# Centring matmuls of the next layer at the attention's end, with identity matmuls, a new order of the last exponents and one bias row

## The diff under test

The four centring matmuls move from the start of the second block to the end of the first, behind the matmuls that make its result, into other accumulator banks, and ten identity matmuls follow them. In the second block `fold` keeps only its one-column matmuls, with five identity matmuls ahead of them. ScalarE copies the products there as before, now with no semaphore of its own. The last four exponent steps are issued in a row, and the weighted sum of the last block but one comes after them, with `start_y(0)` between the two last weighted sums. The value bias is multiplied by the output weights once at step 4, copied to the SBUF by VectorE, and added by GpSimd to the output bias row, so that `start_y` has one matmul instead of two.

```diff
@@ -25,6 +25,7 @@
 QUAD = P // GH
 PARTS = 3
 SCORE_ROWS = PARTS * HD0
+FOLD = (0, 2, 5, 4)
 MAX_ROWS = 3
 STACK_ROWS = SCORE_ROWS + MAX_ROWS
 
@@ -189,7 +190,8 @@
     nc, ps = m.nc, m.ps
     sb = lambda name, shape, dt=F32: ctx.enter_context(nc.sbuf_tensor("a_" + name, shape, dt))
     SC, EX, OUT = 0, 4, 7
-    TURN, Y = (4, 7), (3, 1)
+    TURN, Y = (4, 7), (6, 1)
+    WARM_END = 10
     HALF = S // 2
     UNITS = 2 * NGROUP
     USTEPS = NT // 2 * GH
@@ -249,7 +251,7 @@
     negm, left = sb("negm", [P, NGROUP, NT, GH]), sb("left", [P, 2, GH])
     m_pad = sb("m_pad", [P, NGROUP, NT, GH, QUAD], BF16)
     prob, osb = sb("prob", [P, 3, GH, S]), sb("osb", [P, 2, S])
-    rec = sb("rec", [P, NT, GH])
+    rec, value_row = sb("rec", [P, NT, GH]), sb("value_row", [P, P])
     norm, norm_y = TokenNorm(nc, ctx, "a_norm", phase), TokenNorm(nc, ctx, "a_norm_y", phase)
     tile = lambda t: slice(t * P, (t + 1) * P)
     half = lambda h: slice(h * HALF, (h + 1) * HALF)
@@ -378,14 +380,18 @@
                     last = pe.transpose(ps[:, SC + 2 * (k % 2), tile(t)], osb[:, g % 2, tile(t)], m.ident[:])
                 last.then_inc(s.o_turned, 1)
 
+            def value_bias():
+                pe.matmul(ps[:, OUT, HALF:HALF + P], m.bv[:, 0:1].to_broadcast([P, P]), m.wo[:], start=True,
+                          stop=True).then_inc(s.bias_ready, 1)
+
             def start_y(i):
 
-                out = ps[:, Y[i], HALF:S].rearrange("p (t c) -> p t c", t=2)
-                twice = lambda a: a.unsqueeze(1).to_broadcast([P, 2, P])
-                pe.matmul(out, m.bv[:, 0:1].to_broadcast([P, P]), twice(m.wo[:]), start=True, stop=False,
-                          skip_group_check=True)
-                pe.matmul(out, m.mean_col[:, 0:1].to_broadcast([P, P]), twice(m.bo_row[:]), start=False, stop=False,
-                          skip_group_check=True)
+                if i == 0:
+                    pe.wait_ge(m.loaded_b, 16 * m.loads_b)
+                    pe.wait_ge(s.bias_added, 1)
+                pe.matmul(ps[:, Y[i], HALF:S].rearrange("p (t c) -> p t c", t=2),
+                          m.mean_col[:, 0:1].to_broadcast([P, P]), m.bo_row[:].unsqueeze(1).to_broadcast([P, 2, P]),
+                          start=True, stop=False, skip_group_check=True)
 
             spare = EX + 2
             pe.wait_ge(m.loaded_norm, 16 * m.loads_norm)
@@ -420,8 +426,13 @@
                     group_q(Q_SLOT.index(n))
                 if n in K_SLOT:
                     group_k(K_SLOT.index(n))
-                if n in (0, 2, LAG):
+                if n in (0, 2):
                     keep_warm(m, pe, OUT, 1, HALF)
+                if n == LAG:
+                    pe.wait_ge(s.bias_copied, 1)
+                    keep_warm(m, pe, OUT, 1, HALF)
+                if n == 4:
+                    value_bias()
                 v = (n - max_slot(0)) // USTEPS
                 if 0 <= v < UNITS and max_slot(v) == n:
                     turn_max(v)
@@ -430,12 +441,10 @@
                 q, u = divmod(n - LAG - WEIGH_LAG, GH)
                 if u == WEIGH_AT and 0 <= q < BLOCKS - 2:
                     weigh(q)
-                if n == LAG + STEPS - 3:
+                if n == LAG + STEPS - 1:
                     weigh(BLOCKS - 2)
-                if n == LAG + STEPS - 1:
+                    start_y(0)
                     weigh_last()
-                if n == LAG + STEPS - 1:
-                    start_y(0)
             start_y(1)
             pe.wait_ge(s.dve_served, finish_item(NGROUP - 1) + 1)
             for t in range(NT):
@@ -449,6 +458,12 @@
                 last = pe.matmul(y_at(t), aT[:, t, :], m.wo[:], start=False, stop=True, skip_group_check=True)
                 if t % 2:
                     last.then_inc(s.y_ready, 1)
+            pe.wait_ge(s.prepared, 4 * L1)
+            for i in range(2 * L1):
+                w, part = m.layer[i // 2], i % 2
+                pe.matmul(ps[:, FOLD[i], 0:HID1], m.centre[:], w.w1_scaled[:, part * HID1:(part + 1) * HID1],
+                          start=True, stop=True)
+            keep_warm(m, pe, SC + 3, WARM_END)
 
         @block.scalar
         def _(act):
@@ -558,6 +573,8 @@
                 pool.tensor_tensor(part(2), left[:], part(1), ALU.subtract).then_inc(s.m_split, 1)
                 if v == 3:
                     prepare_scales(m, pool, s)
+                    pool.wait_ge(s.bias_copied, 1)
+                    pool.tensor_tensor(m.bo_row[:], m.bo_row[:], value_row[:], ALU.add).then_inc(s.bias_added, 1)
                 if v in (4, 6):
                     prepare_tables(m, pool, s, v // 2 - 2)
                 if v in (5, 7):
@@ -609,6 +626,9 @@
                     finish(g)
                 if n < STEPS:
                     maxima(n // 2)
+                if n == 4:
+                    dve.wait_ge(s.bias_ready, 1)
+                    dve.tensor_copy(value_row[:], ps[:, OUT, HALF:HALF + P]).then_inc(s.bias_copied, 1)
             dve.wait_ge(s.a_turned, 2)
             dve.tensor_copy(aT[:, 2:4, :].rearrange("p t c -> p (t c)"), ps[:, TURN[1], 0:HALF]).then_inc(s.a_copied_late, 1)
             norm_y.of(dve, chain, y_at, s.normal, ready=(s.y_ready, 1), per=2)
@@ -700,7 +720,7 @@
     IDLE = 5
     GATE, VALUE = (0, 1, 2), (3, 4, 5)
     DOWN = (0, 3, 6, 7)
-    FOLD, BIAS = (2, 4, 5, 7), 3
+    BIAS = 3
 
     with nc.Block() as block:
         @block.sync
@@ -848,11 +868,7 @@
                 pe.matmul(ps[0:rows, VALUE[c], :], w.w1_folded[:, c0:c0 + rows], h_scaled[:], start=True,
                           stop=True).then_inc(s.values_ready, 1)
 
-            def fold():
-                for i in range(2 * L1):
-                    w, part = m.layer[i // 2], i % 2
-                    pe.matmul(ps[:, FOLD[i], 0:HID1], m.centre[:], w.w1_scaled[:, part * HID1:(part + 1) * HID1],
-                              start=True, stop=True).then_inc(s.fold_ready, 1)
+            def fold_bias():
                 for at in range(6 * L1):
                     w, i = m.layer[at // 6], at % 6
                     c0, rows = HCH[i % 3]
@@ -862,7 +878,8 @@
                 last.then_inc(s.fold_bias_ready, 1)
 
             if first:
-                fold()
+                keep_warm(m, pe, 1, WARM_Y)
+                fold_bias()
                 keep_warm(m, pe, 1, WARM_Y)
             for t in range(NT):
                 if first:
@@ -996,7 +1013,6 @@
             act.activation(scratch[:], scratch[:], ACT.Exp).then_inc(s.tables, 1)
             if first:
                 for i in range(2 * L1):
-                    act.wait_ge(s.fold_ready, i + 1)
                     act.activation(m.layer[i // 2].w1_folded[:, i % 2 * HID1:(i % 2 + 1) * HID1],
                                    ps[:, FOLD[i], 0:HID1], ACT.Copy).then_inc(s.folded, 1)
             act.wait_ge(s.y_turned, 1)
```

More of the change, by code:

```diff
@@ L233, in attention_block @@
      s.y_ready, s.y_done, s.normal, s.x_done, s.set_pool, s.a_copied_late, s.pool_parts, s.scaled_q, s.prepared,
-     s.z_done, s.half_set) = phase.new(
+     s.bias_ready, s.bias_copied, s.bias_added, s.z_done, s.half_set) = phase.new(
         "xn_done x_turned xn_copied q_ready k_ready v_ready q_high k_high v_copied scaled selectors k_split q_split "
@@ L237, in attention_block @@
         "o_copied o_turned a_turned a_copied y_ready y_done normal x_done set_pool a_copied_late "
-        "pool_parts scaled_q prepared z_done half_set")
+        "pool_parts scaled_q prepared bias_ready bias_copied bias_added z_done half_set")
     chain = Count(phase.one("dve"))
@@ L666, in local_block @@
      s.mix_ready, s.delta_ready, s.exp_half, s.turned_half, s.copied_half,
-     s.fold_bias_ready, s.bias_folded, s.fold_ready, s.folded) = phase.new(
+     s.fold_bias_ready, s.bias_folded, s.folded) = phase.new(
         "y_ready y_turned in_copied q_ready first_squared qk_ready squared product summed added v_ready "
@@ L672, in local_block @@
         "h_done down_ready y_done normal x_done set_pool set_dve tables z_done bias_done mix_ready "
-        "delta_ready exp_half turned_half copied_half fold_bias_ready bias_folded fold_ready folded")
+        "delta_ready exp_half turned_half copied_half fold_bias_ready bias_folded folded")
     chain = Count(phase.one("dve"))
```

## The computation

```python
x = x + layernorm(attn(layernorm(x)))           # 16 heads of 8, full softmax over 512 keys
x = x + layernorm(local(layernorm(x)))          # 2 inner layers
x = x + layernorm(delta(layernorm(x)))
x = x + layernorm(ffn(layernorm(x)))

def attn(h):
    q, k, v = (heads(h @ W.T + b) for W, b in ((Wq, bq), (Wk, bk), (Wv, bv)))
    return merge(softmax(q * SCALE @ k.T) @ v) @ Wo.T + bo

def local(x):
    for l in range(2):
        x = x + window_attention(shift_token(x)) @ wo[l]
        h = layernorm(shift_token(x)) * ln_g[l] + ln_b[l]
        a, g = split(h @ w1[l] + b1[l])
        x = x + (a * gelu(g)) @ w2[l] + b2[l]
    return x
```

## Where the time went without the edit

| what | value |
|---|---|
| time, median of 2 runs | 333.65 us (332.41 and 334.89) |
| profiled execution: its own time | 334.66 us |
| its span on the slowest core (core 7) | 332.9 us |
| spans of the eight cores | 326.5 to 332.9 us |
| granted clock of cores 0 to 7, mean of the span | 0.897, 0.910, 0.916, 0.899, 0.912, 0.908, 0.883, 0.882 |
| busy: TensorE, VectorE, ScalarE, GpSimd | 281.6, 211.3, 140.4, 89.8 us |

### Profiler output for the unedited kernel

One profiled execution on the slowest core, in us unless ns is written; L12 is line 12 of the kernel. 1 busy time (PEld: TensorE's weight loads), 2 busy tenths in 40 slices (PEclk: granted clock), 3 DMA queues, 4 the chain that ended last, 5 costly groups with the idle time before them and its releaser, 6 DMA issues. The chain is left out here.

```text
span 332.9 us, 7340 instructions; the slowest of 8 cores (326.5 to 332.9 us)
## 1 busy us (share of the span) xinstructions
PE 281.6 (85%) x2912; PEld 213.5 (64%) x2912; DVE 211.3 (63%) x580; ACT 140.4 (42%) x279; POOL 89.8 (27%) x117
## 2 busy tenths in 40 slices
PE   5999999999769978888799779899599995873991
PEld 5647666665549447686384467776578994663951
DVE  3386666660233889976639998747599995314633
ACT  2665665668230556971435569513326200001120
POOL 6711114343030374105654650100231500000201
PEclk9985999999965987999799959999799998555797
DMA  4986000000017440000001300000000000000001
GB/s 111 236 228 158 24 3 0 3 1 2 2 44 183 149 98 2 2 4 2 0 0 35 79 2 0 3 2 0 0 2 2 4 0 2 5 6 0 2 0 32
DMA packets 11010, 11.86 MB, mean 36 GB/s; under 512 B 4832, under 2 KB 7776, under 8 KB 10976
## 3 DMA queue, kind: packets, MB, share of 16 engines
q1 hardware_dynamic: 10832, 11.13, 13.3%
q10 hardware_dynamic: 144, 0.26, 0.3%
HBM read 8.77 MB, written 0.26 MB: 27 GB/s over the span
## 5 line engine op out<-in xcount | busy, mean ns | idle before, releaser
L178 PE MATMUL ps<-ident 128*128 128x128 f32 x364 | 51.1, 302 | 6.7 <-DMA ident<-in_ident 3.6
L178 PEld LDWEIGHTS ps<-ident 128*128 128x128 f32 x364 | 49.0, 216 | 7.9 <-issue 4.0
L574 DVE TENSOR_REDUCE a_negm<-ps 128x2 f32<-128x1024 f32 x32 | 38.5, 1223 | 19.2 <-PE ps L314 18.9
L477 ACT ACTIVATE a_prob<-ps 128x512 f32<-128x512 f32 x64 | 34.0, 603 | 9.4 <-PE ps L346 9.3
L1048 POOL TENSOR_TENSOR b_rot<-b_rot,b_swap 128x1024 f32<-128x1024 f32 x8 | 18.9, 2359 | 24.5 <-DVE b_swap L1093 24.5
L314 PE MATMUL ps<-a_kz,a_qg 128*128 128x512 f32 x64 | 24.5, 468 | 0.3 <-DVE a_kz L603 0.2
L346 PE MATMUL ps<-a_qx,a_kz 128*128 128x256 f32 x128 | 23.9, 306 | 0.7 <-ACT a_prob L477 0.2
L976 ACT ACTIVATE b_prob<-ps,b_low_scaled,b_root 128x128 f32<-128x128 f32 x64 | 23.2, 475 | 1.9 <-DVE b_low_scaled L1119 1.9
L346 PEld LDWEIGHTS ps<-a_qx,a_kz 128*128 128x128 f32 x128 | 20.1, 201 | 5.4 <-ACT a_prob L477 3.2
L352 PE MATMUL ps<-a_prob,a_va 128*32 128x256 f32 x256 | 18.1, 385 | 0.3 <-ACT a_prob L477 0.3
L314 PEld LDWEIGHTS ps<-a_kz,a_qg 128*128 128x128 f32 x64 | 10.8, 209 | 7.2 <-issue 5.9
(11 more groups left out here) (349 smaller groups left out, 629.0 us busy)
## 6 DMA issues: line engine op xcount, KB each, us to landing
b_past<-b_v SPq DMA_DIRECT2D x14, 128.0 KB, 2.3
b_wqkv<-in_b_wqkv SPq DMA_DIRECT2D x2, 768.0 KB, 6.2
c_w_taps<-in_c_taps SPq DMA_DIRECT2D x1, 768.0 KB, 5.2
b_w<-in_b_w SPq DMA_DIRECT2D x2, 341.0 KB, 7.1
b_wo<-in_b_wo SPq DMA_DIRECT2D x2, 256.0 KB, 7.0
b_direct<-in_b_direct SPq DMA_DIRECT2D x2, 256.0 KB, 5.2
b_swap<-in_b_swap SPq DMA_DIRECT2D x2, 256.0 KB, 5.8
a_kz<-a_kg SPq DMA_DIRECT2D x8, 64.0 KB, 2.3
```

The lines of the kernel that those rows point to most:

```text
L178: pe.matmul(m.ps[:, bank, at:at + P], m.ident[:], m.ident[:], start=True, stop=True)
L477: act.activation(prob[:, q % 3, j, :], ps[:, ex_bank(exp_item(e)), :], ACT.Exp).then_inc(s.act_served, 1)
L574: dve.tensor_reduce(negm[:, g, qt, j:j + 2], ps[:, bank:bank + 2, :], AX.X, ALU.max, negate=True).then_inc(s.dve_served, 1)
```

## Forecast, written ahead of the run

TensorE was taken to set the pace where the change acts: 4.7 - 1.1 + 2.2 = 5.8 us, plus 0.61 and 0.2, less 0.4, gave 6.2 us for core 7. Taking 5 us gave 328.6 us, range 326.0 to 331.4 us.

## Measured

New time over old: 0.9832, so faster.

The changed kernel took 329.06 us (median of 11 runs, 326.41 to 329.62) against 334.86 us for the kernel before (10 runs): a ratio of 0.9832, 95% interval 0.9803 to 0.9861, or 5.6 us of 334.86. On another chip, where both were slower, a repetition gave 340.01 against 344.17 us, ratio 0.9876 (0.9809 to 0.9944), or 4.3 us of 344.17. Medians are over all executions and ratios over the fast ones alone, as now and then the cores of one die run some per cent slower at a lower clock.

The account below looks back on a forecast made before the run.

Parts of the forecast that it names:

- Centring off the path, 4.7 us: At the block boundary: eight centring passes move into TensorE's idle time at the attention's end, taking 4.7 us off the path.
- the five identity matmuls that take its place: Ahead of the bias fold in the second block: they cost about 1.1 us without the last one's drain.
- The clock held up over the boundary: Identity matmuls at the attention's end may keep TensorE's clock up into the bias fold; 6.2 us for core 7 if so.
- The bias fold from 4.56 to 2.4 us: Second block's 24 one-column passes shrink from 4.56 to about 2.4 us if the clock stays up, counted as 2.2 us.
- From 6.2 us for core 7 to 5 us for the kernel: Core 7's sum of 6.2 us cut to 5 us, as the clock may fall and the slowest core sets the time.
- about 4 us: Gain put down for cores that were not at half clock for the whole boundary stretch.
- The attention's part, 0.8 us: Inside the attention: ScalarE's 0.61 us gap closed, 0.2 us from dropped value-bias matmuls; about 0.8 us expected when run alone.
- ScalarE's gap of 0.61 us: In the attention: issuing the last four exponents in a row closes this gap, worth 0.61 us.
- the dropped value-bias matmuls: In the attention: dropping them gives another 0.2 us.
- The boundary held back by 0.4 us: At the attention's end: the new TensorE work passes VectorE's end by about 0.4 us and delays the boundary by that.
- A renewed fall of the clock behind the one-column matmuls: After the bias fold: the clock may fall again, costing 1.5 to 2.5 us, likely on one of eight cores.
- the slower end that was feared: Added matmuls delay the boundary and the clock stays down through the projections, paying back the 4.7 us: 335.5 us.

Follow-up runs that it names:

- the centring part alone: Kernel before with only the centring matmuls and identity matmuls moved as in the change, none of the attention's edits: 343.40 us, ratio 0.9882.
- the attention's part alone: Kernel before with only the edits inside the attention; centring stays in the second block, no identity matmuls at the attention's end: 345.98 us, ratio 0.9947.

## Looking back

### Why the prediction was right

The forecast was 328.6 us, 5 us below 333.65 us; the kernel took 329.06 us against 334.86 us measured beside it, 5.8 us less by the medians, and 4.2 us less on a second chip. The main cause is that TensorE's idle time at the attention's end is now filled with the centring matmuls and with identity matmuls: the way from the attention's result matmuls to the scaled y of the next block shrank from 13.6 us to 10.5 us (median of the eight cores' own stretches, in both pairs of traces), and with this part alone, and nothing changed inside the attention, it took 10.4 us and the kernel ran at 0.9882 of the time before. One term of the sum missed, and another was mis-sized.

- **Centring off the path, 4.7 us, less 1.1 us for the five identity matmuls that take its place and 0.4 us for a later boundary: right, and it is two effects.** These three terms make 3.2 us, and the stretch from the result matmuls to y shrank by 3.1 us on the median core. The centring passes had taken 4.89 us behind the boundary because the clock stood at 0.50 after 4.46 us of idleness. With 21 identity matmuls in the idle time and the centring left where it was, they took 2.53 us, and the stretch shrank from 13.45 to 11.8 us; moving the centring as well brought it to 10.5 us. So 1.65 us were the clock and 1.3 us the place of the work. The five identity matmuls delayed the bias fold by 1.19 us on core 3, as forecast.
- **The clock held up over the boundary: right, and it takes the identity matmuls.** With the centring moved but no identity matmuls behind it, TensorE idled for 2.17 us ahead of the block, the clock fell to 0.50 and the bias fold took 4.56 us on core 3; y came 1.35 us later than in the changed kernel. The fall came at another moment on each core: the bias fold started within 1.1 us of each other on the eight cores of that kernel, and took from 2.6 to 4.3 us between its first and last start.
- **The bias fold from 4.56 to 2.4 us: the step that missed.** Core 7 of the one trace was taken for the rule. On the median core the fold took 2.3 us already before the change, 2.4 us in a second trace of the kernel before, as the clock had risen again by then; it takes 2.3 us now. The 2.2 us of this term existed on three of eight cores in the first trace, on one in the second, and on none with the attention's edits alone. On those three cores the forecast fits: their stretch from the result matmuls to y was 15.6 to 15.7 us, 5.1 us above the changed kernel's median, where the terms for it make 5.4 us. The Trainium skill, page "TensorE: Matmul & The Clock Gate", section "What you observe", says that the point at which the clock rises under sustained matmuls varies from run to run. The traces agree that it varies, here between the cores of one execution: in the second trace of the kernel before, TensorE started again at 90.7 to 90.9 us on cores 0, 1 and 5, and the clock was at 1.00 from 94 to 97 us on core 5, rose between 94 and 97 us on core 0 (0.65 on average) and was still at 0.50 up to 99.5 us on core 1.
- **From 6.2 us for core 7 to 5 us for the kernel: a choice, and partly luck.** What was put down for the other cores ("about 4 us") is what the median core shows: 4.2 and 3.95 us at the first projection. The 5 us taken between the two numbers weren't worked out; they lie between the 5.6 and 4.3 us that the ratios of the two pairs give.
- **The attention's part, 0.8 us: right by the milestones, loose by the time.** It moved the result matmuls from 84.95 to 84.2 us, and ScalarE's gap of 0.61 us is gone. Alone it gave 0.9947 of the time before, 1.8 us with an interval of 0.6 to 3.1 us. No run shows what the dropped value-bias matmuls are worth by themselves, for which 0.2 us had been put down.
- **The boundary held back by 0.4 us: right.** On core 3, from the last addition to x (end 89.52 us) to VectorE's first instruction of the next block, it is 0.95 us, where on core 7 of the kernel before it was 0.57 us.
- **A renewed fall of the clock behind the one-column matmuls, 1.5 to 2.5 us on perhaps one core: it comes on all eight, and costs less.** From 94 to 97 us the granted clock of the eight cores was 0.50 to 0.69, and from y to the first projection they took 3.1 to 4.3 us, with a median of 3.4 us. Six cores of two partial kernels (21 identity matmuls in place of the centring, and the centring part alone) stood at 1.00 from 94 to 99.5 us and took 2.4 to 2.5 us. So the fall costs about 1.0 us on the median core. From 99.5 to 104 us the clock was back at 0.89 to 1.00, so that the slower end that was feared, with the clock down through the projections, didn't come. The kernel before took 3.4 to 3.6 us there, so that the change loses by it only on cores 3 and 6, which took 4.3 and 4.2 us.

What stays open is the difference between the two pairs, 5.8 and 4.2 us; their intervals overlap. In the first trace of the kernel before, three cores had their clock at 0.50 between 22 and 30 us and reached the end of the attention 3.9 us after the others. No core did so in the trace after. But two other traces of kernels with the attention as before, the second one of the kernel before and that of the centring part alone, also lacked this long fall, so that its absence can't be booked to the change. Whether it is frequent on the first chip wasn't tried. The two edits inside the attention, the order of the exponents and the one bias row, weren't parted either, and the five identity matmuls that now stand ahead of the bias fold were never left out, so that it isn't shown whether they are needed.

### What to carry to other kernels

Work that depends on nothing near it belongs in the idle time of its engine, and at a boundary it paid twice here: it left the path (1.3 us), and with the identity matmuls behind it TensorE's clock stayed at its upper level for what follows (1.65 us). The gap that remains behind it counts: 2.17 us of idleness without the ten identity matmuls were enough to bring y 1.35 us later. Read a milestone on all eight cores before pricing it, as a duration from the slowest core of one execution can be one that only three of eight cores have.

### What the runs showed of the hardware

The clock can fall while TensorE is busy. In the first trace of the kernel before, TensorE was busy for 13.77 of the 14 us from 14 to 28 us on core 7, and the granted clock was 0.77; the same core in the second trace had 1.00 with 13.67 us busy. On that core and on the two others that reached the end of the attention late it was 0.50 from 22 to 30 us, with TensorE busy for all of the 8 us. After the change it fell to 0.50 behind 24 passes of one column on core 3, with TensorE busy without a break from 91.5 to 97 us. The passes don't bring a fall at once each time: with 21 identity matmuls in place of the centring, four of eight cores ran the same 24 passes and stood at 1.00 up to 99.5 us.

A third level, 0.81, was seen on two of the three chips. From 140 to 180 us core 0 of the changed kernel had 1.00 on the first chip; core 0 of the kernel with the attention's part alone had 0.81 on the third:

```profile
140.00:180.00 40.00, 32.47 (x196) 21.13 (x194) 27.39 (x63) 15.72 (x24) 23.56 (x26) 1.00 0.11 24
```

```profile
140.00:180.00 40.00, 37.40 (x213) 26.44 (x209) 24.32 (x65) 13.83 (x21) 17.96 (x24) 0.81 0.00 1
```

The kernel before took 334.86 us on the first of these chips and 347.53 us on the other, and the second chip, at 344.17 us, reached the first projection as early as the first (102.5 and 102.6 us), so that the difference arises later. So the ratios of this study are to be compared, and not the times. That the first chip is another one than the second and the third is inferred from these times and clocks. The Trainium skill, page "TensorE: Matmul & The Clock Gate", section "Seeing it yourself", names a third clock level of 13/16 that a current limiter imposes on a whole die. The 0.81 here agrees with that figure; on the third chip all eight cores were at 0.79 to 0.81 in this stretch in all four traces. On the second chip it was on cores 2 to 5 of the kernel before and on cores 0, 1, 4 and 5 of the changed kernel, and not on the other four, which are parts of two dies, so that there the traces don't show it as a level of one whole die.
